# A one-core transformer tower: norm power on ScalarE, compact slots, split query/key copies, moved weight loads

## The edit

Seven parts. (1) The power -1/2 of all norms is computed on ScalarE as exp(-0.5 ln v), with one Newton step; very small values are clamped first, and GpSimd's `pow` and the three-step form are gone. (2) `slots_t` holds 16 columns per pair without zeros; GpSimd copies each group's slots into one of two buffers `group_slots` whose zeros are written once, and the last chunk's part of the first group is written there directly. (3) The slot matmuls put even experts on partitions 0 to 63 and odd ones on 64 to 127, so one copy places a chunk. (4) The copies of queries and keys are made in two parts, two banks after the values' projection and one bank after the last projection. (5) The copy of the second half of the attention output moves from ScalarE to VectorE. (6) The loads of the projection weights move from ScalarE's queue to SyncE's, behind the first gathered token rows; those of b1 and Wo come after the first norm. (7) The tables of ScalarE are loaded by hand. The diff, cut to its core:

```diff
-        slots_t = sb("slots_t", KT1 * NPAIR * 32)...rearrange("p (k n c) -> p k n c", k=KT1, n=NPAIR)
+        slots_t = sb("slots_t", KT1 * NPAIR * B)...rearrange("p (k n b) -> p k n b", k=KT1, n=NPAIR)
+        group_slots = sb("group_slots", 2 * KT1 * GP * 2 * B)...rearrange("p (u k n c) -> p u k n c", u=2, ...)
...
         def slot_bank(c):
-            return psum[:, 2 if c == LAST else MB, 0:KT1 * P]
+            return psum[:, 2 if c == LAST else MB, 0:KT1 * J * NPAIR].rearrange("p (k j n) -> p k n j", k=KT1, j=J)
...
         # sync
             sp.wait_ge(pt_summed, 1)
             sp.dma_start(pos_type.rearrange("(p t) d -> p t d", t=2), pt_sb).then_inc(pt_stored, 16)
+            sp.wait_ge(tok_landed[0][J - 1], 16)
+            for n, w in enumerate((wq, wk, wv)):
+                load_rows(sp, lambda j: w_a[:, j, n * D:(n + 1) * D], lambda q: w_b[q, n * D:(n + 1) * D], w, wqkv_loaded)
...
         # gpsimd
-            def power(c):
-                pool.wait_ge(var_ready, c + 1)
-                lo, hi = chain_columns(c)
-                pool.tensor_tensor(rs[:, lo:hi], var[:, lo:hi], neg_half[:, lo:hi], ALU.pow).then_inc(power_ready, 1)
...
-            for c in range(NC + 1):
-                power(c)
+            for c in range(NC):
                 if c + 3 < NC:
                     normalise_embedding(c + 3)
...
+            for g in range(NG):
+                u, pairs = g % 2, slice(g * GP, (g + 1) * GP)
+                done = LAST if g == 0 else NC
+                pool.wait_ge(slots_ready, 2 * done)
+                if g > 1:
+                    pool.wait_ge(w1_used, g - 1)
+                for e in range(2):
+                    q = slice(DB * e, DB * (e + 1))
+                    pool.tensor_copy(group_slots[q, u, :, :, B * e:B * e + J * done], slots_t[q, :, pairs, 0:J * done])\
+                        .then_inc(group_ready, 1)
...
         # tensor
             def slots(c):
                 pe.wait_ge(dispt_ready, c + 1)
                 for k in range(KT1):
-                    ins = mm(slot_bank(c)[:, k * P:(k + 1) * P], router_rows(c)[:, :, k:D:KT1], disp_t, True, True)
+                    for j in range(J):
+                        for e in range(2):
+                            ins = mm(slot_bank(c)[DB * e:DB * (e + 1), k, :, j], router_rows(c)[:, j, k:D:KT1],
+                                     disp_t[:, NE * j + e:NE * (j + 1):2], True, True)
                 ins.then_inc(xs_full, 1)
...
+                pe.wait_ge(group_ready, 2 * (g + 1))
                 if g == 0:
-                    pe.wait_ge(slots_ready, 4 * NC)
+                    pe.wait_ge(last_placed, 2)
...
         # vector
-            def rsqrt(y, v, t):
-                ...
-                for k in range(3):
-                    newton(y, v, t)
...
             def first_norms(e, a):
-                rsqrt(rs[:, lo:hi], var[:, lo:hi], tmp[:, lo:hi])
+                dve.sem_inc(var_ready, 1)
+                dve.wait_ge(power_ready, e + 1)
+                newton(rs[:, lo:hi], var[:, lo:hi], tmp[:, lo:hi])
...
+            def copy_second(c):
+                dve.wait_ge(pv_full, J * c + 2)
+                pv = psum[:, XB + 1, 0:3 * S].rearrange("p (q m) -> p q m", q=3)
+                dve.scalar_tensor_tensor(out=pv_sb[:, 1], in0=pv, scalar=1.0,
+                                         in1=zero.unsqueeze(1).to_broadcast([P, 3, S]), op0=ALU.mult, op1=ALU.add)\
+                    .then_inc(pv_ready[1], 1)
...
                 if c > 0:
                     centre_router(c - 1)
+                copy_second(c)
                 normalise_y(c)
...
         # scalar
+            def power(n, lo, hi):
+                act.wait_ge(var_ready, n + 1)
+                act.activation(log_v[:, lo:hi], var[:, lo:hi], ACT.Ln).then_inc(logged, 1)
+                act.wait_ge(logged, n + 1)
+                if n >= FILL and n < NC:
+                    act.wait_ge(emb_used, n)
+                act.activation(rs[:, lo:hi], log_v[:, lo:hi], ACT.Exp, scale=-0.5).then_inc(power_ready, 1)
...
-            def copy_qk(c):
-                act.wait_ge(qk_full, c + 1)
+            def copy_qk(c, banks):
+                if 2 in banks:
+                    act.wait_ge(qk_full, c + 1)
+                else:
+                    act.wait_ge(v_full, c + 1)
+                b = slice(banks[0], banks[-1] + 1)
                 for e in range(2):
-                    act.activation(qz[:, :, e, :], psum[:, 0:3, 0:S], ACT.Copy, scale=par[:, e:e + 1])...
-                act.copy(k_sb, psum[:, 0:3, S:2 * S]).then_inc(qk_ready, 1)
+                    act.activation(qz[:, b, e, :], psum[:, b, 0:S], ACT.Copy, scale=par[:, e:e + 1])...
+                act.copy(k_sb[:, b], psum[:, b, S:2 * S]).then_inc(qk_ready, 1)
...
             def copy_slots(c):
                 act.wait_ge(xs_full, c + 1)
-                for j in range(J if c < LAST - 1 else 1):
-                    for e in range(2):
-                        act.copy(*slot_block(c, j, e)).then_inc(slots_ready, 1)
+                act.copy(slots_t[:, :, :, J * c:J * (c + 1)], slot_bank(c)).then_inc(slots_ready, 2)
+            act.preload_act_table_set("natural_log_exp_and_others")
+            first_power(0)
+            act.dma_start(b1_sb[0:NE, :], b1).then_inc(b1_loaded, 16)
+            load_rows(act, lambda j: w_o[:, j, :], ..., wo, wo_loaded)
+            first_power(1)
+            copy_pads()
             act.wait_ge(par_ready, 1)
             copy_xat(0)
+            first_power(2)
             copy_v(0)
-            copy_qk(0)
+            copy_qk(0, (0, 1))
+            copy_qk(0, (2,))
...
                 copy_pv(c, 0)
                 if c > 1:
                     copy_dispatch(c - 2)
+                chain_power(c)
+                if c > 1:
                     copy_slots(c - 2)
                 copy_v(c + 1)
-                copy_pv(c, 1)
-                copy_qk(c + 1)
+                copy_qk(c + 1, (0, 1))
+                copy_qk(c + 1, (2,))
...
             dispatch_exp(LAST)
+            act.preload_act_table_set("gelu_and_others")
             copy_dispatch(LAST)
-            copy_slots(LAST)
+            act.wait_ge(xs_full, NC)
+            act.copy(group_slots[0:DB, 0, :, :, J * LAST:B], slot_bank(LAST)[0:DB, :, 0:GP, :]).then_inc(last_placed, 1)
+            act.copy(slots_t[0:DB, :, :, J * LAST:B], slot_bank(LAST)[0:DB]).then_inc(slots_ready, 1)
```

More of the change, by code:

```diff
@@ L35 @@
 FIRST = 3
-MAGIC = float(0x5F3759DF)
+FILL = 3
+TINY = 1e-36
 XB, MB, NBK = 4, 6, 7
@@ L53, in tower_kernel @@
         hidden = sb("hidden", B * D)[:, :].rearrange("p (b d) -> p b d", b=B)
-        slots_t = sb("slots_t", KT1 * NPAIR * 32)[:, :].rearrange("p (k n c) -> p k n c", k=KT1, n=NPAIR)
+        slots_t = sb("slots_t", KT1 * NPAIR * B)[:, :].rearrange("p (k n b) -> p k n b", k=KT1, n=NPAIR)
+        group_slots = sb("group_slots", 2 * KT1 * GP * 2 * B)[:, :].rearrange("p (u k n c) -> p u k n c", u=2, k=KT1, n=GP)
         combine_t = sb("combine_t", B * S)[:, :].rearrange("p (b m) -> p b m", b=B)
@@ L106, in tower_kernel @@
             late, W1C, [J * D, J * D, J * D, 3 * S, J * D, 3 * S, S, S, P, J * P, P, 2 * 2 * DB])
-        (stats, mv, var, rs, tmp, eps, neg_half, small, par, den_y, rec_y, max_c, den_c, rec_c, phi_w), end = carve(
+        (stats, mv, var, rs, tmp, eps, log_v, small, par, den_y, rec_y, max_c, den_c, rec_c, phi_w), end = carve(
             late, max(end, moe_end), [36, 12, 8, 8, 8, 6, 8, 16, 2, J * H, J * H, B, B, B, 6])
@@ L138, in tower_kernel @@
         ones = small[:, 9:10]
+        zero = small[:, 11:12]
         phi_scale, phi_by, phi_len = (phi_w[:, i:i + 1] for i in range(3))
@@ L169, in tower_kernel @@
         pos_read = sem("pos_read")
-        halves_ready = sem("halves_ready")
         var_ready = sem("var_ready")
+        logged = sem("logged")
         power_ready = sem("power_ready")
@@ L194, in tower_kernel @@
         pv_full = sem("pv_full")
-        pv_ready = sem("pv_ready")
+        pv_ready = [sem(f"pv_ready{j}") for j in range(J)]
         yt_full = sem("yt_full")
@@ L213, in tower_kernel @@
         slots_ready = sem("slots_ready")
+        last_placed = sem("last_placed")
+        group_ready = sem("group_ready")
         vec_step = sem("vec_step")
@@ L246, in chain_columns, with first_columns @@
             return (EMB if c + 3 < NC else ATT if c + 2 < NC else ROU), (LEN + J if c > 0 else ROU)
+        def first_columns(e):
+            return EMB, (ATT, ROU, ROU + 1)[e]
         def turn(pe, to, of, rows):
@@ L269, in slot_bank, with load_rows @@
         def slot_bank(c):
-            return psum[:, 2 if c == LAST else MB, 0:KT1 * P]
-        def slot_block(c, j, e):
-            part = slot_bank(c)[DB * j:DB * (j + 1)].rearrange("p (k j n e) -> p j e k n", k=KT1, j=J, e=2)
-            return slots_t[DB * e:DB * (e + 1), :, :, B * e + J * c + j], part[:, j, e]
```

(88 more changed lines are left out.)

8 lines of the change are left out of this document (1 added, 7 removed).

## What the kernel has to compute

```python
# x: (16, 128) ids; D = 192; all float32
h = layernorm(tok_table[x] + pos_table[x] + type_table[types], eps=1e-12) * gamma + beta
# causal attention, 12 heads of 16, weights from a Taylor exponential: 1 + s + s*s/2
n = layernorm(h, eps=1e-5)
q, k, v = n @ Wq, n @ Wk, n @ Wv
h = h + linear_attn_causal(taylor_exp(q), taylor_exp(k), v) @ Wo
# soft mixture of 64 experts, one slot each, hidden width 768
n = l2norm(layernorm(h, eps=1e-5))
logits = n @ (scale * l2norm(phi, axis=0))          # (16, 128, 64)
xs = einsum("bmd,bmn->bnd", n, softmax(logits, over="m"))
ys = gelu(xs @ w1 + b1) @ w2 + b2                    # per expert, 75 MB of weights
h = h + einsum("bnd,bmn->bmd", ys, softmax(logits, over="n"))
```

## Baseline

| what | value |
| --- | --- |
| median of 3 runs | 306.99 us (306.54 to 308.73) |
| profiled execution | 307.01 us, span 305.3 us |
| busy | PE 253.7, DVE 190.3, ACT 101.7, POOL 70.5 us |
| chain that ended last | PE 33%, DMA 32%, DVE 15%, POOL 9%, ACT 5%, issue 5% of the span |
| DMA | 82.25 MB, mean 269 GB/s |
| 100 to 110 us | PE busy 9.99 of 10 us, DVE 8.99, ACT 6.73, DMA share 0.01 |
| 150 to 305 us | PE busy 129.25 of 155 us, DMA share 0.92, 369 GB/s |

### Its profile

The page is one execution under the profiler, slowest core; times in us unless marked ns, Lnnn a source line. Parts: engine busy times, 40 slices in busy tenths (PEclk is TensorE's granted clock), DMA queues, the critical chain, the costliest instruction groups (busy, mean ns, idle before and its releaser), DMA issues.

```text
span 305.3 us, 5910 instructions
## 1 busy us (share of the span) xinstructions
PE 253.7 (83%) x2385; PEld 175.1 (57%) x2385; DVE 190.3 (62%) x506; ACT 101.7 (33%) x222; POOL 70.5 (23%) x72
## 2 busy tenths in 40 slices
PE   2878689799989999977879985998989891898886
PEld 2755366576857777645434545676565570285445
DVE  6689859596878868485240574686556370185445
ACT  0121545468676866844340531002020200110110
POOL 4752878888544211011000000000000000000000
PEclk9959699999999999999998997999999999699999
DMA  5976065847592000039549999999999999999936
GB/s 75 249 228 201 6 212 175 330 71 299 145 421 82 3 2 0 3 128 416 237 176 355 418 421 417 411 424 416 411 422 417 410 427 413 412 426 408 385 117 208
DMA packets 22140, 82.25 MB, mean 269 GB/s; under 512 B 2624, under 2 KB 8480, under 8 KB 18016
## 3 DMA queue, kind: packets, MB, share of 16 engines
q1 hardware_dynamic: 17360, 77.78, 64.9%
q0 software_dynamic: 2208, 2.56, 4.2%
q10 hardware_dynamic: 2544, 1.53, 2.0%
HBM read 80.09 MB, written 1.77 MB: 268 GB/s over the span
## 4 chain that ended last, share of the span: by engine, by line
PE 33%; DMA 32%; DVE 15%; POOL 9%; ACT 5%; issue 5%; SPq 0%; DVEq 0%; POOLq 0%
DMA ring<-in_L_ffn_w_dram 29%; PE psum L430 29%; PE psum L249 4%; POOL late L406 3%; DVE late L784 3%; POOL late L383 2%; POOL late L375 2%; DMA late<-in_L_tok_tok_table_dram,late 2%; DVE ring L779 1%; DVE late L853 1%; DVE late L810 1%; POOL hidden L393 1%; DVE late L763 1%; DVE late L764 1%; DVE late L765 1%
## 5 line engine op out<-in xcount | busy, mean ns | idle before, releaser
L430 PE MATMUL psum<-late 128*128 128x192 f32 (+3 forms) x432 | 81.4, 338 | 8.5 <-DVE late L1047 4.0
L430 PEld LDWEIGHTS psum<-late 128*128 128x128 f32 (+1 forms) x432 | 70.3, 201 | 18.1 <-issue 7.7
L430 PE MATMUL psum<-ring 128*32 128x128 f32 (+5 forms) x908 | 63.1, 326 | 9.3 <-ACT ring L1153 3.8
L430 PEld LDWEIGHTS psum<-ring 128*32 128x32 f32 (+3 forms) x908 | 43.2, 149 | 22.9 <-issue 10.4
L430 PE MATMUL psum<-ring,late 128*32 128x384 f32 (+2 forms) x428 | 44.4, 491 | 1.8 <-ACT late L1264 1.8
L430 PE MATMUL psum<-ring,slots_t 128*32 128x384 f32 x384 | 35.3, 519 | 7.8 <-DMA ring<-in_L_ffn_w_dram 7.4
L1065 DVE TENSOR_TENSOR hidden<-hidden,psum 128x384 f32<-128x384 f32 x64 | 35.4, 554 | 9.5 <-PE psum L430 4.6
L779 DVE SCALAR_TENSOR_TENSOR ring<-ring,late 128x512 f32<-128x512 f32 x48 | 32.4, 718 | 7.3 <-ACT ring L1165 6.1
L430 PEld LDWEIGHTS psum<-ring,late 128*32 128x32 f32 (+1 forms) x428 | 20.5, 125 | 21.3 <-issue 21.3
L249 PE MATMUL psum<-ident,late 128*128 128x128 f32 x112 | 18.6, 283 | 13.3 <-DVE late L853 4.6
L1165 ACT ACTIVATE ring<-psum 128x512 f32<-128x512 f32 x48 | 26.1, 595 | 10.7 <-PE psum L430 10.7
(11 more groups left out here) (112 smaller groups left out, 226.3 us busy)
## 6 DMA issues: line engine op xcount, KB each, us to landing
ring<-in_L_ffn_w_dram SPq DMA_DIRECT2D x59, 1152.0 KB, 11.3
ring<-in_L_ffn_w_dram SPq DMA_DIRECT2D x8, 576.0 KB, 5.9
out_dram<-hidden SPq DMA_DIRECT2D x8, 192.0 KB, 2.0
late<-in_L_ffn_w_dram SPq DMA_DIRECT2D x1, 1152.0 KB, 13.0
late<-in_L_tok_tok_table_dram,late POOLq DMA_INDIRECT x16, 5.1
ring<-in_L_tok_type_table_dram SPq DMA_DIRECT2D x1, 192.0 KB, 3.5
ring<-in_L_attn_Wq_dram ACTq DMA_DIRECT2D x2, 96.0 KB
ring<-in_L_attn_Wk_dram ACTq DMA_DIRECT2D x2, 96.0 KB
```

The source lines that it names most:

```text
L430: return pe.matmul(to, of, by, start=start, stop=stop, skip_group_check=True)
```

## Forecast, written ahead of the run

Attention and routing pipeline bounds to 151 us, then the expert weights' stream: 307 - 4 - 1.5 + 1.5 + 0.5 - 1.5 + 0.5 = 302.5 us, range 297.5 to 307.5.

## Measured

Run time stayed within half a per cent, down by 0.41%.

| | before | after |
| --- | --- | --- |
| median of 20 runs | 307.09 us (305.91 to 308.73) | 306.13 us (304.31 to 308.40) |
| ratio | | 0.9959, 95% interval 0.9940 to 0.9978 |
| profiled execution | 307.01 us, span 305.3 us | 304.31 us, span 302.6 us |
| busy: PE, DVE, ACT, POOL | 253.7, 190.3, 101.7, 70.5 us | 255.2, 185.2, 98.4, 62.3 us |

A forecast was written before the change was run, and what follows sets the result against it.

The forecast's parts named there:

- What binds: Whole kernel: attention and routing pipeline bounds up to 151 us, then the expert weights' stream; pipeline gains or losses arrive whole.
- The chunks: Steady chunks: -4 us for split copies, -1.5 for slot placement and power, +1.5 for small slot matmuls.
- splitting the copies of queries and keys: Steady chunks: the score matmuls' wait for the copies should go, about 0.6 us in each of seven chunks, 4 us.
- taking the power off GpSimd and for fewer slot copies: Steady chunks: one ScalarE copy in place of four, and power off GpSimd's queue, gain 1.5 us more.
- twelve small slot matmuls: Steady chunks: each chunk's slot matmuls become twelve small ones, costing 0.2 us a chunk, 1.5 us.
- The start: Before chunk 0: TensorE waits for later projection weights, position rows and filler behind; norms about 1 us shorter each; 0.5 us lost.
- The sentence on the other side: Weights 4 us later, filler behind them, slot matmuls 0.8 us a chunk: about 310.5 us; slower by over 1% had 0.13.
- The faster norms: Start: the norms were to become about 1 us shorter each.
- The tail: Last chunk to experts: last slot copies and last two powers give about 1.5 us, a gelu table load takes back 0.5.
- the last slot copies and powers: Tail: the last slot copies and the last two powers were to give about 1.5 us.
- a table load: Tail: a table load for the gelu was to cost 0.5 us.

## Afterwards

### Why the prediction was right about what binds and wrong in its sum

The forecast was 302.5 us from 307, that is 4.5 us gained; 1.3 us were measured (306.13 against 307.09 us, ratio 0.9959). The main cause is the way the loads were moved: the projection weights wait for the first token rows, b1 waits for the first norm, and the copies of the padded weights stand behind the second norm. Together they take about 3 us: with these loads and the order of the copies put back, the first expert matmul came 3.0 us sooner (147.27 against 150.29 us), and the kernel took 301.17 us, ratio 0.9768 to before. The second cause is the stretch from the last chunk to the experts, which was to gain 1.0 us and lost 1.4 to 1.5.

**What binds: right.** The forecast took the attention pipeline as the bound up to 151 us, and the expert weights' stream as a stage of fixed length behind it. From the first expert matmul to the end, eight profiles of seven kernels show 152.9 to 153.9 us, while that matmul itself stands between 147.3 and 155.9 us. What the pipeline gains or loses arrives at the end.

**The chunks: right in the sum, and a little better than forecast.** The forecast had -4 us for splitting the copies of queries and keys, -1.5 for taking the power off GpSimd and for fewer slot copies, +1.5 for twelve small slot matmuls in place of three: -4.0. Measured between the scores of chunk 0 and chunk 7: -4.9 and -5.2 us in two profiles. With the split undone alone this stretch grew by 3.5 us; with the power put back on GpSimd alone by 2.3. The two are not independent. The forecast gave the split 0.6 us in each of seven chunks, but before, the score matmuls of only the last two chunks waited that 0.62 us; ahead of chunks 2 to 5 TensorE had already waited 0.6 to 2.1 us for a centring behind GpSimd's power. With the power back on GpSimd and the copies still split, the scores of chunks 3 to 5 came 13.34, 13.86 and 13.23 us behind those of the chunk before, as in the kernel before (13.35, 13.86 and 13.24). The split paid there only because the power moved too. The slot matmuls cost about 0.1 us a chunk: 24 records of TensorE (two for each matmul) took 1.24 us in the steady chunks against 1.15 for 6. The forecast's 0.2 us a chunk was an estimate without a row behind it.

**The start: the step that failed.** The forecast counted 0.5 us lost. Chunk 0's scores came 2.2 and 2.3 us later than before. It had seen the right wait, TensorE for the weights, and the 2.7 us of position rows and 3.44 us of filler behind it, but had priced the loads too low. Twelve issues of about half a microsecond begin when the token rows have landed (11.0 us), end at 17.7, and the copies that follow the last of them start at 21.3 us, where they ran at 15.0 before. TensorE had used the old slack up to 18.5 us, so 3.5 us of the delay remain at its position rows. About 0.8 us of it are back by the first transposes, as the filler took 2.83 us in place of 3.44, and 0.5 more by the scores, which wait 1.14 us for the split copies in place of 1.60. A second barrier was not seen at all: these copies now stand behind the second norm's exponential in ScalarE's order, and can't start before 20.0 us. With the wait for the token rows taken away alone, the last weight was issued 2.9 us sooner and the first transposes came only 0.65 us sooner (26.87 us; 304.19 us median); there the copies began right behind that exponential, with no wait for a load. With everything about the loads put back, b1 and the copies' order too, they came 3.3 us sooner. The kernel before, with only the projection weights' loads moved, became slower by 1.0% (310.19 us). The sentence on the other side (weights 4 us late, the filler behind them) thus named the mechanism that acted; it had been given too little of the sum. The faster norms are real, the second one's centring starts 3.2 us earlier, but nothing waits for it. A third barrier lies close behind the second: TensorE's transposes of b1, which now loads behind the first norm, end at 19.3 us when the wait for the token rows is gone, and at 16.1 with all loads put back. From these instants, an estimate for the 4.1 us at the position rows (21.62 against 17.53 us) is 0.9 for the wait for the token rows, 1.4 for the copies' order and 1.8 for b1, taken away in this order; the last two were not run apart.

**The tail: the second step that failed.** The forecast had -1.5 us from the last slot copies and powers, and +0.5 for a table load. From chunk 7's scores to the first expert matmul the changed kernel took 26.7 to 26.8 us against 25.3. The slot copies gave about 0.6 us: a wait behind them is gone (0.3) and the last placement is shorter (0.3). The powers gave nothing: in this stretch of the kernel before, TensorE never waits for a centring. The table load cost what was put down: 0.4 us, a gap of 1.3 instead of 0.9 us. It took 1.28 us on ScalarE; the Trainium skill's page "ScalarE activation tables: per-element evaluation and per-set limits", section "What a function is on this engine", has functions of two sets one load of 1283 ns apart, and the trace agrees. What had not been counted is TensorE's clock: it was granted 1.00 around the last output projection before, and 0.56 and 0.57 in two profiles after, so that its six matmul records took 2.93 us instead of 1.56, and TensorE was 1.6 us late behind it. All six profiles of kernels with the new stages show a fall there, between 131 and 148 us, and 2.30 to 2.93 us for these records; the two with the old ones (the kernel before, and the same with its loads moved) have none, and 1.56 us. It also falls with the loads put back, with the copies of queries and keys whole, and with the chunks' power on GpSimd, so it needs none of these three. What brings it about was not found. The small slot matmuls just ahead are a candidate; that is an argument and not shown.

**Between runs.** The changed kernel's mean granted clock ranges from 0.933 to 0.949, and its time from 308.4 to 304.3 us with it. The Trainium skill's "TensorE: Matmul & The Clock Gate", section "What's actually happening", says that the activity monitor runs free, so that one kernel meets it at different phases from run to run; the two profiles of the changed kernel agree as far as the clock falls in the same stretches by different amounts (0.81 and 0.72 from 136 to 140 us). A difference of 1 us between two single profiles is therefore not yet a difference between two kernels.

### What to carry to other kernels

A load that is moved behind an event costs the event's time plus all its issues and its landing: add these up and compare the sum with the instruction that first needs the data, before counting what the freed queue or bandwidth gives. Look also at what stands behind a wait in the same queue: a copy placed after a norm in program order waits for the norm, even where its own data is there. A gain in the norms is worth nothing while the matmuls wait for weights. And look for the wait that a removed one was hiding: the split copies paid in chunks 3 to 5 only together with the faster power.

### What the runs showed of the hardware

- Twelve matmuls with 64 stationary columns and 32 moving ones took 1.24 us in the steady chunks, three with 128 and 128 took 1.15; behind a wait, in the stretch ahead of the experts, they took 1.25 and 1.31. For the same product, four times as many pieces cost 0.1 us or nothing.
- A logarithm and an exponential of 8 columns took 0.21 us each on ScalarE, and `pow` on 8 columns 1.65 to 2.23 us on GpSimd (1.01 to 1.08 us for 4 columns), in the kernel before.
- TensorE's granted clock fell around the last output projection in all six profiles with the new stages: its six matmul records took 2.30 to 2.93 us, against 1.56. The gaps ahead of it in the profile after (0.65, 0.18, 0.35 and 0.57 us) are those of the kernel before, where the clock did not fall.
